# Layer-norm statistics of a fused transformer block: an aggregation instruction for seven small operations, epsilon on Pool, and stages moved to other slots

## The chip, the cores and the metric

The kernel runs on one core of a Trainium2 chip. The core has five engines with instruction streams of their own: PE (TensorE, matrix products and transposes, which write to the eight PSUM banks), DVE (VectorE), ACT (ScalarE), POOL (GpSimd) and SP (SyncE, which here only issues DMAs). They meet through semaphores. The metric is the time of one execution on the device, in microseconds (us); lower is better.

## What is computed

One transformer block over x of 8 rows x 512 tokens x 128 channels (a row is one element of the batch). The reference, cut to what matters:

```python
h = layernorm(x) * (1 + ca) + sa
q, k, v = rope(silu(h @ Wq)), rope(silu(h @ Wk)), h @ Wv        # 16 heads of 8
out = ((q @ k.T) * tril) @ v * sigmoid(h @ Wg1 @ Wg2)           # causal, no softmax
x = x + ga * (layernorm(out) * ln_w + ln_b) @ Wo                # x1
h = layernorm(x) * (1 + cb) + sb
z = layernorm(h) * ln1_w + ln1_b                                # inside the ffn
h = h + softmax(q2 @ k2.T / sqrt(8)) @ v2 @ w_proj              # q2, k2, v2 = z @ w_qkv
z = layernorm(h) * ln2_w + ln2_b
h = h + expert(z)            # one of 8 experts (128 -> 512 -> 128, gelu) for each token
x = x + gb * h
```

So each row of the batch has five layer norms: of x (LN_X), of the gated output of the causal attention (LN_ATTN), of x1 (LN_X1), of the modulated h (LN_H), and of h before the router (LN2, in the code the one with k=1). All statistics are of 128 channels for each token; the tokens of a row are four tiles of 128.

## The kernel before

**Slots.** Softmax attention is the long part: 16 heads x 4 tiles of queries give 64 tiles of scores (128 x 512) for a row. The scores are formed twice. In the first pass PE writes a tile to bank 0 or 1 (`max_scores`, L1137) and DVE takes the maximum of each query (`negmax`, L1518). In the second PE writes the transposed scores with the maximum already subtracted to bank 2 or 3 (`shifted_scores`, L1167), ACT takes the exponential (`exps`, L898), and PE multiplies four such tiles at a time with the values (`weighted_values`, L1183). Time is cut into slots: in each slot every engine issues its part of one tile of the first pass and of one of the second. The second pass runs `LAG_S2` = 25 slots behind the first, the products `LAG_PV` = 10 behind that. A new row begins every `PERIOD` = 72 slots, so that of 72 slots 64 carry a first-pass tile and 64 a second-pass tile. In the row's own count the first pass fills slots 0 to 63 and the second 25 to 88; the next row's slot 0 is slot 72. One turn of the loop covers slots 27 (`HEAD` = 64 + 25 + 10 - 72) to 98. There are eight rows; turns i = 1 to 5 are a hardware loop, the others are unrolled.

**Stages.** All else is put between the tiles. A stage is a generator that yields the slot at which it goes on; `Stage.go_on(slot)` lets it run until it yields a later slot. A number that is below the slot reached (`LN2_AT` = 21 behind `PROJ_AT` = 33, say) has no effect: the work follows at once. Each engine walks the same slots with its own part of each stage. In turn i they are `finish(i-1)` (last output of attention, projection, LN2, routing), `values(i)`, `branch(i+1)` (LN_X1, LN_H and the projections to q2 and k2), `outputs(i)`, and `inputs(i+2)` (LN_X, q, k, v, the causal attention in units from slot 71, LN_ATTN, output product, x1). Since every engine takes its instructions in order, one that waits holds up its later slots; and as scores have two banks, PE can be at most two tiles ahead of DVE in the first pass and of ACT in the second.

**One layer norm.** DVE runs `bn_stats` (L1320) over each of the four tiles, which leaves count, mean and variance sum of the even and of the odd channels; then seven operations on 128 x 4 numbers make mean and variance of them (L1326 to L1334), with a wait for their own completion (`settle`, L1314) ahead of the first, the fourth and the seventh. The last one adds epsilon, writes `vareps` and signals Pool. Pool's `rsqrt` raises `vareps` to the power -0.5 (L646) and multiplies it with minus the mean (L649); ACT then normalises four tiles (`normalize`, L798), mostly ahead of a transpose on PE (L961).

**Pool's order** in one turn: root of LN_X1, `modulate` (L683, L687: h from the normalised x1), root of LN2, `finish` (L707, L710: gated residual of the previous row), roots of LN_H and LN_X, `split`, `scatter`, `cross`, `rotate`, `query_blocks`, root of LN_ATTN. SP issues DMAs in a written order too; among them are the packed rows of q2 and k2 for each quarter of a row (L512, L516) and the shifts for the second pass (`send_shift`, L523).

After the eight rows, a last part (from about 850 us) sorts tokens by expert and runs the expert layers; it has no layer norm.

Of the kernel before, what the change touches and what calls it, by code (L numbers as in the profile page):

```python
# [23 lines left out]
ALU = mybir.AluOpType  # L24
# [3 lines left out]
P = 128  # L28
# [4 lines left out]
LNS = 4  # L33

DVE_STEPS = 71
# [10 lines left out]
PERIOD = 72  # L46
# [3 lines left out]
P_AT, PROJ_AT, LN2_AT, T2_AT, LOGITS_AT, ROUTE_AT, COUNT_AT = 30, 33, 21, 39, 41, 42, 46  # L50
VALUES_AT = 29

LN_X1_AT, LN_H_AT, T_H_AT, KEY_AT = 29, 37, 44, (47, 48)

LN_X_AT, T_X_AT, QKV_AT, GATE_AT, ROPE_AT, TURN_AT, T_QK_AT = 45, 51, (52, 54, 55, 56), 25, 45, 84, 66
UNITS_AT, ATTENDS_AT = (71, 73, 75, 77, 79, 81, 82, 85), (78, 82, 83, 87)
LN_ATTN_AT, T_ATTN_AT, OUT_AT, X1_AT = 89, 96, 98, 108
NORM_X_AT, NORM_ATTN_AT, NORM_X1_AT, NORM_H_AT, NORM2_AT = 48, 93, 33, 42, 37
# [89 lines left out]
def build(nc, a, out, scratch, slots):  # L148
# [8 lines left out]
    with ExitStack() as ctx:  # L157
# [31 lines left out]
        moments = sb("moments", [P, 2, 3, NT])  # L189
# [434 lines left out]
        def _(pool):  # L624
            nc.gpsimd.memset(minus_half[:, :], -0.5).then_inc(zeroed, 1)
            nc.gpsimd.memset(v_heads[:, :, :, :].rearrange("p a b c -> p (a b c)"), 0.0).then_inc(zeroed, 1)
            nc.gpsimd.memset(aux[:, 1, :], 0.0).then_inc(aux_ready, 1)
            nc.gpsimd.memset(vones[:, :, :, :].rearrange("p a b c -> p (a b c)"), 0.0).then_inc(zeroed, 1)
            pool.wait_ge(zeroed, 3)
# [92 lines left out]
            def softmax_row(before, after, ahead):  # L722
# [15 lines left out]
                if ahead is not None:  # L738
                    cross(ahead)
                    rotate(ahead)  # L740
                    for c in range(NT):
                        query_blocks(ahead, c)
                    rsqrt(var_ready, rstd_ready, ahead * LNS + LN_ATTN + 1)
# [8 lines left out]
            rsqrt(var_ready, rstd_ready, LN_ATTN + 1)  # L752
# [3 lines left out]
            with pool.Fori(1, B - 2) as i:  # L756
                roots[:] = [(i - 1) * (LNS + 1) + so_far, 0]
                softmax_row(i - 1, i + 1, i + 2)
                assert roots[1] == LNS + 1, roots
            roots[:] = [(B - 3) * (LNS + 1) + so_far, 0]  # L760
# [22 lines left out]
        def _(act):  # L783
# [18 lines left out]
            def inputs(row):  # L802
# [4 lines left out]
                if is_row(row, 0):  # L807
                    act.wait_ge(zeroed, 2)
# [136 lines left out]
        def _(pe):  # L945
# [60 lines left out]
            def inputs(row, core):  # L1006
# [16 lines left out]
                if is_row(row, 0):  # L1023
                    pe.wait_ge(prepared, PREPARED)
                    pe.wait_ge(zeroed, 4)
# [249 lines left out]
        def _(dve):  # L1275
# [40 lines left out]
            def variances(at, src, eps, signal, k=0):  # L1316
# [49 lines left out]
            def inputs(row):  # L1366
# [5 lines left out]
                yield from variances(LN_X_AT, x, EPS, var_ready)  # L1372
# [24 lines left out]
                yield from variances(LN_ATTN_AT, tiles(6), 4 * EPS, var_ready)  # L1397
# [246 lines left out]
```

## Time and profile before

| | us |
|---|---|
| median of 3 runs | 968.75 |
| lowest, highest | 968.21, 969.64 |
| the profiled execution, its own time | 969.27 |
| its span from first to last instruction | 967.4 |

| engine | busy us | share of the span |
|---|---|---|
| PE | 772.1 | 80% |
| DVE | 643.3 | 66% |
| ACT | 507.6 | 52% |
| POOL | 297.2 | 31% |

The profile is that of one execution. "Busy" is the time in which an engine has an instruction in execution; waits on semaphores are not in it. Busy time of PE is no measure of PE at its peak, since matrix products overlap. The granted clock of PE is given as a share of its full speed.

### The profile page before, as it was taken

To read this page: it belongs to the slowest core of one execution; us is meant where nothing else is said; L and a number is where in the kernel's file an instruction comes from. 1 tells how busy PE (TensorE), PEld (TensorE's weight loads), DVE (VectorE), ACT (ScalarE), POOL (GpSimd) and SP (SyncE) were. 2 spreads that over 40 slices of the span, in tenths; PEclk is the share of its full clock that TensorE was granted. 3 is DMA by queue.
4 is the path that set the end of the run, shared out by engine and by line. 5 is a ranking of instruction groups with operands and counts; after the bars stand their busy time and mean duration, and the time that the engine had idled before them with its cause. 6 is when DMAs were issued, how large, how long until landed. Compare 5 with 4: busy or idle time off the path is not lost.

```text
span 967.4 us, 16938 instructions
## 1 busy us (share of the span) xinstructions
PE 772.1 (80%) x4951; PEld 358.8 (37%) x5027; DVE 643.3 (66%) x1580; ACT 507.6 (52%) x1026; POOL 297.2 (31%) x317
## 2 busy tenths in 40 slices
PE   4635778897899789978997899799976889718996
PEld 1322342333333333433243333333332233217996
DVE  2433797488867986798679768967795487043453
ACT  2114028635763576357636763676365656615663
POOL 2523403402360236024503350335032002033564
PEclk9766799999899989999999999999999999958998
DMA  3204101301240125013300420042004201184441
GB/s 106 90 12 137 46 12 59 103 24 34 78 136 16 33 96 126 4 33 108 117 13 20 141 85 22 11 150 76 22 2 164 55 23 61 24 261 112 124 130 52
DMA packets 64906, 70.58 MB, mean 73 GB/s; under 512 B 8627, under 2 KB 56392, under 8 KB 64864
## 3 DMA queue, kind: packets, MB, share of 16 engines
q1 hardware_dynamic: 60960, 60.85, 21.6%
q0 software_dynamic: 3328, 8.41, 2.4%
q10 hardware_dynamic: 576, 0.79, 0.3%
q8 instruction: 22, 0.36, 0.2%
q14 instruction: 20, 0.16, 0.1%
HBM read 35.96 MB, written 23.84 MB: 62 GB/s over the span
## 4 chain that ended last, share of the span: by engine, by line
issue 33%; PE 28%; POOL 15%; DVE 11%; ACT 9%; another core or an unknown queue 1%; DMA 1%; POOLq 1%; SPq 1%; ACTq 0%; DVEq 0%
PE bank L1183 6%; PE bank L1137 5%; DVE negmax L1518 4%; PE bank L1167 4%; PE bank L977 4%; POOL out L774 4%; POOL rstd L646 3%; ACT exps L898 3%; POOL q_blocks L663 3%; PE bank L1020 2%; ACT norm L798 2%; PE bank L961 2%; PE bank L998 2%; DVE scores_m L1345 1%; DVE stats L1320 1%
## 5 line engine op out<-in xcount | busy, mean ns | idle before, releaser
L898 ACT ACTIVATE exps<-bank 128x512 f32<-128x512 f32 x512 | 292.4, 596 | 243.1 <-PE bank L1167 178.3
L1518 DVE TENSOR_REDUCE negmax<-bank 128x1 f32<-128x512 f32 x512 | 333.9, 683 | 94.9 <-PE bank L1137 85.6
L1137 PE MATMUL bank<-k_packed,q_pairs 128*128 128x512 bf16 x503 | 198.6, 399 | 52.5 <-DVE negmax L1518 45.9
L1167 PE MATMUL bank<-q_pairs,k_packed 128*128 128x512 bf16 x446 | 174.1, 392 | 28.7 <-ACT exps L898 18.3
L646 POOL TENSOR_TENSOR rstd<-vareps,minus_half 128x4 f32<-128x4 f32 x40 | 40.8, 1019 | 439.3 <-DVE vareps L1334 439.3
L1183 PE MATMUL bank<-exps,vones 128*32 128x512 f32 x1024 | 139.9, 617 | 5.8 <-ACT yT L903 5.3
L1137 PEld LDWEIGHTS bank<-k_packed,q_pairs 128*128 128x128 bf16 x512 | 49.5, 97 | 226.1 <-DVE negmax L1518 156.1
L1167 PEld LDWEIGHTS bank<-q_pairs,k_packed 128*128 128x128 bf16 x512 | 50.4, 101 | 131.7 <-ACT exps L898 85.0
L1345 DVE TENSOR_TENSOR scores_m<-bank,table 128x1024 f32<-128x1024 f32 x64 | 78.2, 1224 | 31.3 <-PE bank L977 30.8
L977 PE MATMUL bank<-q_blocks,kT 64*128 64x512 f32 x256 | 75.2, 671 | 7.0 <-DVE scores_m L1345 4.9
L663 POOL TENSOR_TENSOR q_blocks<-qT,table 128x1024 f32<-128x1024 f32 x32 | 59.7, 1896 | 20.8 <-ACT qT L825 20.8
L774 POOL DMA_INDIRECT out<-x,q_blocks x40 | 41.5, 1038 | 20.8 <-POOL pauses L639 18.5
L1249 PE MATMUL bank<-exps,yT 128*128 x320 | 43.9, 280 | 1.1 <-ACT yT L931 1.0
L1239 PE MATMUL bank<-vones,silu_qk 128*128 128x128 f32 x320 | 44.7, 285 | 0.0
L1429 DVE RECIPROCAL recip<-bank 128x16 f32<-128x16 f32 x32 | 8.0, 251 | 53.0 <-PE bank L1083 53.0
L961 PE MATMUL bank<-table,norm 128*128 128x128 f32 x96 | 17.9, 318 | 31.3 <-ACT norm L798 25.6
L1239 PEld LDWEIGHTS bank<-vones,silu_qk 128*128 128x128 f32 x320 | 40.5, 199 | 0.8 <-issue 0.4
L699 POOL TENSOR_TENSOR tanh_qk<-silu_qk,table 128x512 f32<-128x512 f32 x16 | 24.6, 1557 | 52.7 <-DVE silu_qk L1377 52.7
L798 ACT ACTIVATE norm<-x,offset,rstd 128x128 f32<-128x128 f32 x64 | 26.3, 482 | 26.0 <-POOL offset L649 26.0
L1249 PEld LDWEIGHTS bank<-exps,yT 128*128 128x128 f32 x320 | 39.0, 192 | 2.3 <-issue 2.1
L1586 DVE COPY silu_qk<-exps 128x512 f32 x40 | 17.1, 428 | 33.3 <-PE bank L1239 29.8
L889 ACT ACTIVATE shiftT<-bank 8x512 bf16<-8x512 f32 x32 | 18.4, 575 | 38.8 <-PE bank L1156 38.7
(165 smaller groups left out, 1038.5 us busy)
## 6 DMA issues: line engine op xcount, KB each, us to landing
k_packed<-packed_rows SPq DMA_DIRECT2D x32, 256.0 KB, 2.8
q_pairs<-packed_rows SPq DMA_DIRECT2D x128, 64.0 KB, 2.5
q_blocks<-slots SPq DMA_DIRECT2D x40, 192.5 KB, 2.4
packed_rows<-parts SPq DMA_DIRECT2D x24, 256.0 KB
packed_rows<-parts SPq DMA_DIRECT2D x8, 384.0 KB
packed_rows<-parts SPq DMA_DIRECT2D x24, 128.0 KB
x<-in_x SPq DMA_DIRECT2D x8, 256.0 KB, 2.9
rows<-modulation SPq DMA_DIRECT2D x8, 256.0 KB, 8.4
```

What stands on the lines that cost most here:

```text
L646: nc.gpsimd.tensor_tensor(rstd[:, k], vareps[:, k], minus_half[:, :], ALU.pow).then_inc(root_ready, 1)
L663: nc.gpsimd.tensor_tensor(q_blocks[:, c], qT[:, c * P:(c + 1) * P].unsqueeze(1) .broadcast_to([P, HEADS // 2, P]), const("half_mask").unsq ...
L774: pool.indirect_dma_start(out_rows, bass.IndirectOffsetOnAxis(ap=z_in[:, r, TOKEN].bitcast(U32), axis=0), y_tile[:, r % 4, :], None, bound ...
L898: nc.scalar.activation(exps[:, w % EXP_RING, j, :], bank[:, 2 + m % 2, :], ACT.Exp, scale=SCALE).then_inc(exp_ready, 1)
L977: last = mm(bank[:, b + half, :].rearrange("p (h n) -> p h n", n=P), tile(kT[on, :], c), q_blocks[on, c, HJ * n:HJ * (n + 1), :], start=Tr ...
L1137: mm(bank[:, a % 2, :], tile(q_pairs[:, g, j], t), k_part(g, j), start=True, stop=True)\
L1167: mm(bank[:, 2 + m % 2, :], tile(k_part(g, j), t), q_pairs[:, g, j], start=True, stop=True).then_inc(s2_mm, 1)
L1183: last = mm(bank[QR * j:QR * (j + 1), 4, on], vones[:, t, HJ * g + j, :], exps[:, w % EXP_RING, j, on], start=t == part == 0, stop=t == NT ...
L1239: last = mm(tile(bank[:, 2 + r % 2, :], t), tile(w1_tile[:, r % 2], t), zT[:, r % 2, :], start=True, stop=True)
L1249: last = mm(bank[:, 6 + r % 2, 0:P], tile(geluT[:, r % 2], t), w2[:, bass.ds(e, 1), t, :].rearrange("p a n -> p (a n)"), start=t == 0, sto ...
L1345: V.tensor_tensor(scores_m[:, c % 2].rearrange("p (a b) j n -> p b a j n", b=2)[:, n], bank[:, b:b + 2, :].rearrange("p a (j n) -> p a j n ...
L1518: V.tensor_reduce(negmax[:, g, j, t:t + 1], bank[:, a % 2, :], AX, ALU.max, negate=True)\
```

## The change

**Statistics.** On DVE the seven operations go. In their place stands one `bn_aggr` for each tile of tokens (four), which takes the six numbers of `bn_stats` and gives mean and variance. A `memset` of one column (`idle`) ahead of them carries the wait of the single `settle` that is left. DVE no longer negates the mean, nor adds epsilon.

**Pool.** `rsqrt` gets two operations on 128 x 4 numbers ahead of the power: variance plus epsilon (or four times it, for LN_ATTN), and the mean times -1. The product with the root follows as before. The constants that they need are set once, at the start.

**Slots.** `PERIOD` goes from 72 to 71, so a turn covers slots 28 to 98. In the loop these numbers of the stages have an effect: LN_X1 goes from slots 29 to 31 to slot 28 alone, the value product from 29 to 28, LN_X from 45 to 44, and the last attend of the causal attention and LN_ATTN from 87 and 89 to 88 and 90; ACT's `NORM_X1_AT` goes from 33 to 31. The other new numbers lie where the stage goes on at once either way.

```diff
-PERIOD = 72
+PERIOD = 71
...
-LN_X1_AT, LN_H_AT, T_H_AT, KEY_AT = 29, 37, 44, (47, 48)
+LN_X1_AT, LN_H_AT, T_H_AT, KEY_AT = 26, 37, 44, (47, 48)
...
-            def rsqrt(ready, done, count, k=0):
+            def rsqrt(ready, done, count, k=0, doubled=False):
 
                 pool.wait_ge(ready, count)
+                nc.gpsimd.tensor_tensor(vareps[:, k], moments[:, k, :, 1], epsilons[:, int(doubled), :], ALU.add)\
+                    .then_inc(root_ready, 1)
+                nc.gpsimd.tensor_tensor(offset[:, k], moments[:, k, :, 0], minus_one[:, :], ALU.mult)\
+                    .then_inc(root_ready, 1)
+                pool.wait_ge(root_ready, roots[0] + roots[1] + 1)
                 nc.gpsimd.tensor_tensor(rstd[:, k], vareps[:, k], minus_half[:, :], ALU.pow).then_inc(root_ready, 1)
-                roots[1] += 1
+                roots[1] += 3
                 pool.wait_ge(root_ready, roots[0] + roots[1])
-                nc.gpsimd.tensor_tensor(offset[:, k], moments[:, k, 0, :], rstd[:, k], ALU.mult).then_inc(done, 1)
+                nc.gpsimd.tensor_tensor(offset[:, k], offset[:, k], rstd[:, k], ALU.mult).then_inc(done, 1)
...
-                (mean_e, var_e), (mean_o, var_o) = ((stats[:, k, :, n], stats[:, k, :, n + 1]) for n in (1, 4))
-                mean, diff, var = (moments[:, k, n, :] for n in range(3))
-                step(V.tensor_tensor(mean, mean_e, mean_o, ALU.add))
-                step(V.tensor_tensor(diff, mean_e, mean_o, ALU.subtract))
-                step(V.tensor_tensor(var, var_e, var_o, ALU.add))
-                settle()
-                step(V.tensor_scalar(mean, mean, -0.5, None, ALU.mult))
-                step(V.tensor_tensor(diff, diff, diff, ALU.mult))
-                step(V.tensor_scalar(var, var, 1.0 / P, eps, ALU.mult, ALU.add))
-                settle()
-                V.scalar_tensor_tensor(vareps[:, k], diff, 0.25, var, ALU.mult, ALU.add).then_inc(signal, 1)
+                V.memset(idle[:, :], 0.0)
+                for t in range(NT):
+                    last = V.bn_aggr(moments[:, k, t, :], stats[:, k, t, :])
+                last.then_inc(signal, 1)
```

DVE in the loop, at LN2 (slot 34), before: the seven operations stand between `bn_stats` and the next maximum.

```order
L1446 TENSOR_TENSOR h_kept<-bank,h_kept 128x512
L1320 BN_STATS stats<-h_kept 128x6 x4
...
L1326 TENSOR_TENSOR moments<-stats 128x4
L1327 TENSOR_TENSOR moments<-stats 128x4
L1328 TENSOR_TENSOR moments<-stats 128x4
...
L1330 TENSOR_SCALAR moments<-moments 128x4
L1331 TENSOR_TENSOR moments<-moments 128x4
L1332 TENSOR_SCALAR moments<-moments 128x4
...
L1334 SCALAR_TENSOR_TENSOR vareps<-moments 128x4
...
L1518 TENSOR_REDUCE negmax<-bank 128x1
```

The same place in the changed kernel, whose line numbers are some lines higher (L1522 is the maximum):

```order
L1450 TENSOR_TENSOR h_kept<-bank,h_kept 128x512
L1331 BN_STATS stats<-h_kept 128x6 x4
...
L1335 MEMSET idle 128x1
L1337 BN_AGGR moments<-stats 128x2 x4
...
L1522 TENSOR_REDUCE negmax<-bank 128x1
```

Two groups of instructions stand where seven operations and two more waits stood; the maxima on either side are the same.

PE at the end of a turn, before: the transposes of the normalised attention output (L961 from `norm`, slot 96) stand one maximum tile ahead of the next row's first shifted scores (L1167, slot 97).

```order
L1183 MATMUL bank<-exps,vones 32x512 x4
...
L1137 MATMUL bank<-k_packed,q_pairs 128x512
L961 MATMUL bank<-table,norm 128x128 x4
...
L1137 MATMUL bank<-k_packed,q_pairs 128x512
...
L1167 MATMUL bank<-q_pairs,k_packed 128x512
...
L1083 MATMUL bank<-table,yT 128x128 x4
...
L1053 MATMUL bank<-attn_wo,pT 128x128 x4
```

In the changed kernel the transposes are L972 and the shifted scores L1178:

```order
L1194 MATMUL bank<-exps,vones 32x512 x4
...
L1148 MATMUL bank<-k_packed,q_pairs 128x512
L972 MATMUL bank<-table,norm 128x128 x4
...
L1178 MATMUL bank<-q_pairs,k_packed 128x512
...
L1148 MATMUL bank<-k_packed,q_pairs 128x512
...
L1094 MATMUL bank<-table,yT 128x128 x4
...
L1064 MATMUL bank<-attn_wo,pT 128x128 x4
```

The first shifted scores moved up one slot, to right behind the transposes; the transposes kept their slot, while the statistics that they depend on (LN_ATTN) are one slot later.

## Rows read from the trace of the kernel before

**Rows 1.** Stretches by engine: turn 0 (no finish stage), then turn 1.
```profile
core 0: us, PE busy (x) PEld busy (x) DVE busy (x) ACT busy (x) POOL busy (x), PEclk, DMA share, GB/s
139.92:228.91 88.99, 76.86 (x497) 28.89 (x505) 63.52 (x141) 53.88 (x111) 22.60 (x19) 1.00 0.19 60
228.91:324.26 95.35, 83.43 (x533) 33.79 (x542) 75.22 (x179) 56.38 (x117) 30.49 (x28) 0.96 0.22 67
```

**Rows 2.** The same view of parts of turn 2: slots 27 to 43.
```profile
325.70:336.40 10.70, 7.40 (x47) 3.98 (x46) 10.39 (x35) 7.33 (x16) 3.75 (x4) 1.00 0.08 25
336.40:345.20 8.80, 6.61 (x31) 2.72 (x33) 8.57 (x22) 4.95 (x10) 4.87 (x6) 0.81 0.01 1
```

**Rows 3.** Timeline (start, length, engine, line, operation): DVE and POOL at LN2, turn 2.
```profile
333.08 0.88 DVE L1320 BATCH_NORM_STATS2 stats<-h_kept 128x6 f32<-128x128 f32 x4
333.49 1.28 POOL L683 TENSOR_TENSOR h<-norm,mod_bc 128x512 f32<-128x512 f32 x1 [1.93 <-ACT norm L798]
333.99 0.79 DVE L1326 TENSOR_TENSOR moments<-stats 128x4 f32<-128x4 f32 x1
334.84 1.26 POOL L687 TENSOR_TENSOR h<-h,mod_bc 128x512 f32<-128x512 f32 x1
334.97 1.17 DVE L1330 TENSOR_SCALAR moments<-moments 128x4 f32<-128x4 f32 x1
336.31 0.16 DVE L1334 SCALAR_TENSOR_TENSOR vareps<-moments 128x4 f32<-128x4 f32 x1
```

**Rows 4.** Timeline: LN_H of turn 2, from its first small operation.
```profile
340.41 0.15 DVE L1326 TENSOR_TENSOR moments<-stats 128x4 f32<-128x4 f32 x1
341.80 1.19 POOL L710 TENSOR_TENSOR rows<-rows,x_kept 128x512 f32<-128x512 f32 x1
341.86 1.15 DVE L1331 TENSOR_TENSOR moments<-moments 128x4 f32<-128x4 f32 x1
343.13 0.16 DVE L1334 SCALAR_TENSOR_TENSOR vareps<-moments 128x4 f32<-128x4 f32 x1
```

**Rows 5.** Timeline: the seven operations at LN_H of turn 0, first, second and last.
```profile
153.18 0.15 DVE L1326 TENSOR_TENSOR moments<-stats 128x4 f32<-128x4 f32 x1
153.25 0.16 DVE L1327 TENSOR_TENSOR moments<-stats 128x4 f32<-128x4 f32 x1
...
153.87 0.16 DVE L1334 SCALAR_TENSOR_TENSOR vareps<-moments 128x4 f32<-128x4 f32 x1
```

**Rows 6.** Single lines over the run: count, shortest, median and longest in ns.
```profile
L1320 DVE BATCH_NORM_STATS2 stats<-h_kept x32: 275/277/295, 237.6 to 848.3; 128x6 f32<-128x128 f32 x32
L1304 DVE MEMSET y<- x1: 59/59/59, 12.5 to 12.5; 128x1 f32 x1
L649 POOL TENSOR_TENSOR offset<-moments,rstd x40: 198/200/207, 15.4 to 850.7; 128x4 f32<-128x4 f32 x40
```

**Rows 7.** Groups by line, DVE from 234 to 725 us: count | busy us, mean ns.
```profile
L1330 DVE TENSOR_SCALAR moments<-moments 128x4 f32<-128x4 f32 x28 | 13.5, 483 | 1.0
```

**Rows 8.** Timeline: PE and ACT behind LN2 of turn 2.
```profile
337.15 0.58 PE L1137 MATMUL bank<-k_packed,q_pairs 128*128 128x512 bf16 x1 [1.99 <-DVE negmax L1518]
338.19 0.60 ACT L898 ACTIVATE exps<-bank 128x512 f32<-128x512 f32 x1 [3.04 <-remote]
```

**Rows 9.** Timeline: end of turn 2, slots 88 to 97.
```profile
410.77 0.37 SPq L512 DMA_DIRECT2D k_packed<-packed_rows  x1
413.41 0.16 DVE L1334 SCALAR_TENSOR_TENSOR vareps<-moments 128x4 f32<-128x4 f32 x1
413.51 3.08 DVE L1518 TENSOR_REDUCE negmax<-bank 128x1 f32<-128x512 f32 x5
417.00 0.60 PE L961 MATMUL bank<-table,norm 128*128 128x128 f32 x4
417.20 1.94 DVE L1518 TENSOR_REDUCE negmax<-bank 128x1 f32<-128x512 f32 x3 [0.61 <-PE bank L1137]
417.65 0.38 PE L1167 MATMUL bank<-q_pairs,k_packed 128*128 128x512 bf16 x1
```

More of the change, by code:

```diff
@@ L33 @@
 LNS = 4
-DVE_STEPS = 71
+DVE_STEPS = 41
 LAG_S2 = 25
@@ L43 @@
 Y_AT = (57, 69, 98)
-PERIOD = 72
+PERIOD = 71
 HEAD = 64 + LAG_S2 + LAG_PV - PERIOD
 FIRST_HEAD = 32
-P_AT, PROJ_AT, LN2_AT, T2_AT, LOGITS_AT, ROUTE_AT, COUNT_AT = 30, 33, 21, 39, 41, 42, 46
-VALUES_AT = 29
-LN_X1_AT, LN_H_AT, T_H_AT, KEY_AT = 29, 37, 44, (47, 48)
[L55 to L58, printed above, removed]
+P_AT, PROJ_AT, LN2_AT, T2_AT, LOGITS_AT, ROUTE_AT, COUNT_AT = 30, 33, 14, 39, 41, 42, 46
+VALUES_AT = 16
+LN_X1_AT, LN_H_AT, T_H_AT, KEY_AT = 26, 37, 44, (47, 48)
+LN_X_AT, T_X_AT, QKV_AT, GATE_AT, ROPE_AT, TURN_AT, T_QK_AT = 44, 51, (52, 54, 55, 56), 21, 36, 87, 66
+UNITS_AT, ATTENDS_AT = (71, 73, 75, 77, 79, 81, 82, 85), (78, 82, 83, 88)
+LN_ATTN_AT, T_ATTN_AT, OUT_AT, X1_AT = 90, 96, 98, 112
+NORM_X_AT, NORM_ATTN_AT, NORM_X1_AT, NORM_H_AT, NORM2_AT = 48, 93, 31, 42, 37
 PIECES = 1
@@ L188, in build @@
         stats = sb("stats", [P, 2, NT, 6])
-        moments = sb("moments", [P, 2, 3, NT])
+        moments = sb("moments", [P, 2, NT, 2])
+        epsilons = sb("epsilons", [P, 2, NT])
+        minus_one = sb("minus_one", [P, NT])
+        idle = sb("idle", [P, 1])
         vareps = sb("vareps", [P, 2, NT])
@@ L625, in _ @@
             nc.gpsimd.memset(minus_half[:, :], -0.5).then_inc(zeroed, 1)
+            nc.gpsimd.memset(epsilons[:, 0, :], EPS).then_inc(zeroed, 1)
+            nc.gpsimd.memset(epsilons[:, 1, :], 4 * EPS).then_inc(zeroed, 1)
+            nc.gpsimd.memset(minus_one[:, :], -1.0).then_inc(zeroed, 1)
             nc.gpsimd.memset(v_heads[:, :, :, :].rearrange("p a b c -> p (a b c)"), 0.0).then_inc(zeroed, 1)
@@ L742, in softmax_row @@
                         query_blocks(ahead, c)
-                    rsqrt(var_ready, rstd_ready, ahead * LNS + LN_ATTN + 1)
+                    rsqrt(var_ready, rstd_ready, ahead * LNS + LN_ATTN + 1, 0, True)
             rsqrt(var_ready, rstd_ready, 1)
@@ L751, in _ @@
                 query_blocks(0, c)
-            rsqrt(var_ready, rstd_ready, LN_ATTN + 1)
+            rsqrt(var_ready, rstd_ready, LN_ATTN + 1, 0, True)
             softmax_row(None, 0, 1)
@@ L756, in _ @@
             with pool.Fori(1, B - 2) as i:
[L757 removed]
+                roots[:] = [(i - 1) * 3 * (LNS + 1) + so_far, 0]
                 softmax_row(i - 1, i + 1, i + 2)
[L759 to L760 removed]
+                assert roots[1] == 3 * (LNS + 1), roots
+            roots[:] = [(B - 3) * 3 * (LNS + 1) + so_far, 0]
             softmax_row(B - 3, B - 1, None)
@@ L1371, in inputs @@
                     dve.wait_ge(norm_ready, row * LNS)
-                yield from variances(LN_X_AT, x, EPS, var_ready)
+                yield from variances(LN_X_AT, x, var_ready)
                 for t in range(NT):
@@ L1395, in inputs @@
                 dve.wait_ge(attn_transposed, row + 1)
-                yield from variances(LN_ATTN_AT, tiles(6), 4 * EPS, var_ready)
+                yield from variances(LN_ATTN_AT, tiles(6), var_ready)
                 yield X1_AT
@@ L1410, in branch @@
                 dve.wait_ge(x1_ready, row + 1)
-                yield from variances(LN_X1_AT, x1, EPS, var_ready)
+                yield from variances(LN_X1_AT, x1, var_ready)
                 yield LN_H_AT
                 dve.wait_ge(h_ready, row + 1)
-                yield from variances(LN_H_AT, h, EPS, var_ready)
+                yield from variances(LN_H_AT, h, var_ready)
                 for part in range(2):
@@ L1448, in finish @@
                 dve.wait_ge(x2_ready, row + 1)
-                yield from variances(LN2_AT, h_kept, EPS, var2_ready, 1)
+                yield from variances(LN2_AT, h_kept, var2_ready, 1)
                 yield NORM2_AT
```

8 lines of the change are left out of this document (4 added, 4 removed).

## The prediction

> **What bounds the kernel now.** I read the stretches by engine first [rows 1]. Turn 1 takes 95.4 us, of which PE is busy for 83.4, DVE for 75.2, ACT for 56.4 and POOL for 30.5 us. No engine is full over the turn; what counts is which is full in which part. Between slots 27 and 43 [rows 2] it is DVE: 10.39 of 10.70 us, then 8.57 of 8.80, while PE has 7.40 and 6.61 us of work there and its granted clock drops to 0.81 in the second part. So in this stretch an operation less on DVE can shorten the turn.
>
> Then the timeline of that stretch. At LN2 [rows 3] the seven small operations run from 333.99 to 336.31 + 0.16 = 336.47, 2.48 us. At LN_H of the same turn [rows 4] it is 340.41 to 343.29, 2.88 us. The same seven in turn 0, which has no `finish` [rows 5], take 153.18 to 154.03, 0.85 us. The difference is in single operations: L1326 takes 0.79 us and L1330 1.17 us where Pool's L683 and L687 run beside them, and L1331 1.15 us beside Pool's second product of `finish`; each ends as the Pool operation ends (333.99 + 0.79 = 334.78, L683 ends at 334.77). So DVE is held by Pool, for 2.48 + 2.88 - 2 x 0.85 = 3.7 us a turn. While it is, PE has its two tiles out and waits (1.99 us), and ACT waits 3.04 us [rows 8]. `bn_stats` beside L683 is not held: the 32 over h_kept lie between 275 and 295 ns [rows 6], and four of them take 0.88 us with L683 starting in their middle [rows 3].
>
> **The change part by part.**
>
> *The new operations on DVE.* The trace shows no `bn_aggr`. From below I take the pace of small operations that need not wait for each other: L1326 and L1327 start 0.07 us apart and the last of the seven takes 0.16 us [rows 5]; with 59 ns for a memset of one column [rows 6] that is 0.06 + 3 x 0.07 + 0.16 = 0.43 us. From above four `bn_stats`, which read 128 numbers where `bn_aggr` reads six: 0.88 us [rows 3] + 0.06 = 0.94 us. I take 0.45 us, as six inputs are nearer to the small operations. Against an undisturbed 0.85 us each layer norm then saves DVE 0.40 us (at the upper bound it costs 0.09 more). The Trainium skill, "VectorE: DVE Perf Modes", section "The DRAIN you can't avoid", says that the next operation does not start until the pipe is empty; by that, four aggregations would take 0.06 + 4 x 0.16 = 0.70 us as an estimate, and the time below would be about 4 us higher (0.25 us x 28 layer norms x 0.54). The row speaks against it: operations of 0.15 us start 0.07 us apart.
>
> *The holding.* `bn_aggr` has one input in SBUF like `bn_stats`, and I take it that it is not held either. Turns 1 to 6 have both `modulate` and `finish`, so there are six times two held stretches: 3.7 us x 6 = 22 us of DVE time. The row of L1330 over these turns bears it out: 28 of it have a mean of 483 ns, where the small operations of turn 0 take 0.15 to 0.16 us, so this line alone loses (483 - 160) x 28 = 9 us [rows 5, 7]. The six turns hold 28 layer norms (the last lacks LN_X and LN_ATTN), so the plain saving is 28 x 0.40 = 11 us more: 33 us of DVE work in all, 5.7 us in a full turn.
>
> *What of it shortens the turn.* Turn 1 against turn 0 [rows 1] shows what DVE time is worth: with `finish` and its holding DVE is busy for 75.22 - 63.52 = 11.7 us more, and the turn is 95.35 - 88.99 = 6.36 us longer. That is 0.54 us of time for each us of DVE work (PE got 6.6 us more work too, so this is not DVE's alone). 33 x 0.54 = **17.9 us**, 3.1 us in a full turn. The upper end is 1 for 1, because DVE has no idle time to speak of in slots 27 to 43: 33 us.
>
> *The clock.* PE idles 2 us behind LN2, and in the part that follows its granted clock is 0.81 [rows 2, 8]. Its 6.61 us of busy time there would be 5.4 us at full clock. If the stall shrinks the drop should go, at least in part. Most of those 1.2 us would now lie beside DVE's work; I take a quarter, 0.3 us a turn, **1.8 us**.
>
> *The other layer norms.* Forty in all, 28 in the six turns. The four of turn 0 save 4 x 0.40 x 0.54 = **0.9 us**. The last eight lie in the start or the end, on chains of latency, where 0.40 us less on DVE meets 0.45 us more on Pool: nothing.
>
> *Pool.* Two more operations of 128 x 4 stand ahead of each power; the one of this kind takes 200 ns [rows 6]. With some 25 ns between two of them the root comes 0.45 us later after the statistics are there. Pool is busy for 30 of 95 us, so its time is covered; its latency is not always. LN2's root is behind `modulate`, which still ends at 336.10 in the old timing, and LN_H's root behind the two operations of `finish`, so the statistics that are now ready earlier will wait for Pool there. That is one reason to stay with 0.54. If Pool's order keeps ACT waiting at the normalisation of h, up to 1 us a turn of the gain is lost.
>
> *One slot less, and the moved stages.* No work goes; one first-pass tile moves into the stretch without maxima, where DVE idles, and one second-pass tile into the stretch without exponentials. Against that stands the end of the turn [rows 9]. The statistics of LN_ATTN end at 413.57 and PE's transposes start at 417.00: 3.43 us by way of Pool and ACT. Five maxima of 0.62 us lay beside it (3.08 us), and DVE idled 0.61 us. With LN_ATTN a slot later and the transposes at slot 96 as before, four maxima (2.5 us) stand beside 3.43 + 0.45 = 3.9 us, so about 1 us more idles. A slot that carries both tiles costs no less than a maximum of 0.62 us on DVE and at most the mean of 95.4 / 72 = 1.3 us. Between -0.4 and +0.7 us a turn; I take 0. LN_X1 all in slot 28 sets Pool and ACT going two maxima earlier, and DVE then does 0.88 + 0.45 us in one piece, during which PE has two tiles out: nothing either way.
>
> The sum is 17.9 + 1.8 + 0.9 = 20.6 us, and 969.3 - 20.6 = 948.7 us against the profiled execution. Its own time lies 0.5 us over the median of 968.75, so I predict **948.2 us**.
>
> **The rivals.**
>
> *DVE bounds slots 27 to 43 alone, and the saving comes in full.* For it: DVE idles 0.3 and 0.2 us there. Against it: Pool's order and PE's 7.4 us of 10.7. Then 33 + 1.8 + 1.6 for turn 0 = 36 us go: 932 us. Chance 0.12.
>
> *The aggregation is held by Pool as well, or it costs as much as the seven.* Each is one input and one output, but so is L1330 (a scalar operation on SBUF), and that one was held for 1.17 us, so one input alone does not protect. If held, only the plain saving remains: 32 x 0.40 x 0.54 = 6.9 us, 962 us. If it is not held but at the upper bound of 0.94 us, (22 - 28 x 0.09) x 0.54 = 10.5 us go: 958 us. Chance 0.12. The Trainium skill, "SBUF — State Buffer", section "Who interferes with whom", names copy, cast and scalar operations as the one-input operations that can take the port pair shared with GpSimd, and lets the others with one SBUF input go free; L1330 at 1.17 us and `bn_stats` at 295 ns at most fit that, and by it the held case falls away.
>
> *Both, or what is won on DVE is lost to Pool's 0.45 us.* 967 to 970 us. Chance 0.03.
>
> *Slower: the end of the turn becomes a stall.* At slot 96 PE waits in order for the normalised attention output and, behind it, for the shifts of the second pass, whose DMAs queue on SP behind the load that begins at 410.77; from there to the first shifted scores at 417.65 it is 6.9 us [rows 9], now with a slot less. The price: 1 us for the chain above, up to 1.3 us for the transfer, and if PE stands still for 2 us the clock may fall as it does behind LN2, another 1.2 us: 3.5 us at each of the six turns' ends with a next row (0 to 5), 21 us, and once more at the first row's, 24.5: 972 us. It decides from 20.6 / 7 = 2.9 us for each such place. Against it: the old idle time there is 0.61 us, and the two waits overlap. Chance 0.05.
>
> *The forecast*, 940 to 956 us: 0.68.
>
> **How the numbers follow.** The range takes the forecast and both neighbours, 931 to 962 us; left out are the slower case, no change, and the outer parts of the neighbours, under 2 in 10. 0.2% of this time, 1.9 us, is about what a measurement can tell from no change. Faster by more: 0.68 + 0.12 + 0.12 = 0.92. Within: 0.03. Slower: 0.05.
>
> **What the profile after would show.** At LN2 and LN_H the time from the memset to the end of the last aggregation is 0.4 to 0.5 us with Pool's large operations running beside it; 2 us there means it is held, 0.9 that it is dear. A turn takes 92.0 us where it took 95.4 [rows 1]. The granted clock of the part behind LN2 is above 0.81. DVE is busy for about 5.7 us less a turn. PE idles behind the transposes of slot 96 for about 1 us; much more says that the slots were the wrong part. The prediction fails low if turns come near 89 us, where DVE's time counts in full, and high if ACT waits for Pool's root of h for more than 1 us.

## The result, and the profile after

The changed kernel takes 963.75 us (median of 7 runs, 959.59 to 965.68) beside 969.62 us for the kernel before on the same chip: a ratio of 0.9939, 95% interval 0.9919 to 0.9958. Faster, by 6 us where 20.6 were forecast, and above the range of 931 to 962 us. The profiled execution took 964.63 us.

The page of the changed kernel, to be read against the table of before (PE 772.1, DVE 643.3, POOL 297.2 us):

```profile
span 962.8 us, 16991 instructions
...
PE 782.7 (81%) x5026; PEld 363.0 (38%) x5027; DVE 609.2 (63%) x1500; ACT 506.9 (53%) x1026; POOL 309.7 (32%) x400
...
q14 instruction: 39, 0.32, 0.1%
```

DVE has 34 us less to do; the forecast had 33 us in the six full turns. PE's 10 us more is no finding: the trace of before lacks 75 of PE's records (4951 where this one has 5026 for the same matrix products), most of them of the shifted scores, and the mean granted clock of the two is nearly the same (0.934 before, 0.932 after). The kernel e6 below, which has all records and no stall, has PE busy for 772.4 us. The last line is from the part on DMA queues: the queue that brings in DVE's instructions moved 39 packets, 0.32 MB, so 8 KB each. Before it was 20 packets and 0.16 MB. (That the queue is DVE's is read from its count, which goes with edits of DVE's instructions alone, as e2 and e6 below.)

The same stretches by engine as in [rows 1], turns 0 to 3 of the changed kernel:

```profile
141.98:229.18 87.20, 78.11 (x507) 29.02 (x506) 62.54 (x134) 53.57 (x111) 23.85 (x27) 1.00 0.19 61
229.18:319.84 90.66, 82.51 (x543) 33.41 (x542) 69.93 (x169) 56.38 (x117) 31.94 (x38) 1.00 0.23 70
319.84:415.85 96.01, 84.49 (x543) 34.79 (x542) 70.10 (x169) 56.29 (x117) 31.80 (x38) 0.96 0.23 66
415.85:511.64 95.79, 84.34 (x543) 34.59 (x542) 70.11 (x168) 56.29 (x117) 31.84 (x38) 0.96 0.22 66
```

Turn 1 is 4.7 us shorter than before (90.66 against 95.35), more than the 3.4 forecast. Turns 2 to 5, with the same work, take 95.6 to 96.0 us: 0.9 us more than before on average (383.2 against 379.7 us for the four). So the change did what it should, and from turn 2 on something takes all of it back. It shows at the start of each of these turns. Timeline of DVE, turn 2 (in brackets the idle time before and what ended it; "issue" means that the engine waited for nothing that the profile shows):

```profile
319.84 0.69 DVE L1405 TENSOR_TENSOR silu_qk<-bank,mod_bc 128x512 f32<-128x512 f32 x1 [0.60 <-PE bank L1064]
320.65 0.69 DVE L1410 TENSOR_TENSOR x<-silu_qk,x 128x512 f32<-128x512 f32 x1
323.72 0.49 DVE L1331 BATCH_NORM_STATS2 stats<-x 128x6 f32<-128x128 f32 x2 [2.38 <-issue]
326.07 0.49 DVE L1331 BATCH_NORM_STATS2 stats<-x 128x6 f32<-128x128 f32 x2 [1.87 <-issue]
...
329.43 0.63 PE L1148 MATMUL bank<-k_packed,q_pairs 128*128 128x512 bf16 x1
```

DVE stands still twice, 4.2 us in all: ahead of the four independent `bn_stats` of LN_X1 and in the middle of them. The tile that they read was finished at 321.34, before either wait was over, and the profile shows nothing else that they waited for. PE then waits 5.40 us for DVE's maximum and ACT 6.50 us for PE, and PE comes back with 0.63 us for each matrix product of this size (the last row, from PE's timeline), where it otherwise takes 0.38; its granted clock between 321 and 332 us is 0.73 in the mean. The same pair of waits stands at 419.8, 515.5 and 611.3 us, so there is one pair in each of turns 2 to 5. The kernel before has no wait of DVE on "issue" between 100 and 850 us.

Turns 1 to 5 are the hardware loop, so turns 2 to 5 are the four that begin with a jump back. Over these four turns the queue of DVE's instructions moves 20 packets in the changed kernel and none before. Of the five of turn 2 one falls between 319 and 322 us and two between 324 and 327, about the two waits; the other two fall between 340 and 410 us, where DVE does not wait for "issue". From the view of the DMA queues, 315 to 700 us, changed kernel:

```profile
q14 instruction: 20, 0.16, 0.2%
```

The statistics themselves came out as described. LN2 of turn 2, beside Pool's second product of `modulate` (the place of [rows 3]), DVE and Pool:

```profile
334.07 0.87 DVE L1331 BATCH_NORM_STATS2 stats<-h_kept 128x6 f32<-128x128 f32 x4
334.99 0.18 DVE L1337 BATCH_NORM_AGGREGATE moments<-stats 128x2 f32<-128x6 f32 x1
335.08 0.28 DVE L1337 BATCH_NORM_AGGREGATE moments<-stats 128x2 f32<-128x6 f32 x3
335.28 1.85 DVE L1522 TENSOR_REDUCE negmax<-bank 128x1 f32<-128x512 f32 x3
...
333.88 1.27 POOL L698 TENSOR_TENSOR h<-h,mod_bc 128x512 f32<-128x512 f32 x1
335.44 0.20 POOL L652 TENSOR_TENSOR vareps<-moments,epsilons 128x4 f32<-128x4 f32 x1 [0.29 <-DVE moments L1337]
335.59 0.20 POOL L654 TENSOR_TENSOR offset<-moments,minus_one 128x4 f32<-128x4 f32 x1
335.74 1.02 POOL L657 TENSOR_TENSOR rstd<-vareps,minus_half 128x4 f32<-128x4 f32 x1
```

From the end of `bn_stats` to the next maximum it is 0.34 us, where the seven took 2.48; the four aggregations take 0.37 us from the first start to the last end. L698 runs until 335.15 and holds none of it. At LN_H of the same turn Pool's first product of `finish` (338.94 to 340.12) lies beside all four:

```profile
338.94 1.18 POOL L718 TENSOR_TENSOR rows<-h_kept,rows 128x512 f32<-128x512 f32 x1 [1.90 <-ACT rows L809]
339.10 0.17 DVE L1337 BATCH_NORM_AGGREGATE moments<-stats 128x2 f32<-128x6 f32 x1
339.19 0.28 DVE L1337 BATCH_NORM_AGGREGATE moments<-stats 128x2 f32<-128x6 f32 x3
```

Over the whole run the aggregations stay within 179 ns (count, shortest, median, longest in ns):

```profile
L1337 DVE BATCH_NORM_AGGREGATE moments<-stats x160: 146/149/179, 13.2 to 845.2; 128x2 f32<-128x6 f32 x160
```

### The profile page after: what moved, and what is told of

It is laid out like the page before. It is cut to its first block, busy times and chain, and to the rows that moved or that the text cites. A ratio compares the mean times of both kernels' runs of the same rounds, so it can differ in the third digit from the quotient of the medians.

```text
span 962.8 us, 16991 instructions
## 1 busy us (share of the span) xinstructions
PE 782.7 (81%) x5026; PEld 363.0 (38%) x5027; DVE 609.2 (63%) x1500; ACT 506.9 (53%) x1026; POOL 309.7 (32%) x400
## 4 chain that ended last, share of the span: by engine, by line
PE 30%; issue 28%; POOL 14%; ACT 14%; DVE 9%; DMA 1%; SPq 1%; POOLq 1%; ACTq 1%; DVEq 0%
PE bank L1194 6%; PE bank L1178 5%; PE bank L1148 5%; ACT norm L809 5%; POOL out L785 4%; POOL q_blocks L674 3%; ACT exps L909 3%; DVE negmax L1522 3%; PE bank L972 3%; PE bank L988 3%; PE bank L1031 2%; POOL rstd L657 2%; DVE stats L1331 2%; PE bank L1009 1%; ACT pT L803 1%
## 5 line engine op out<-in xcount | busy, mean ns | idle before, releaser
L1522 DVE TENSOR_REDUCE negmax<-bank 128x1 f32<-128x512 f32 x512 | 334.2, 682 | 106.7 <-PE bank L1148 105.6
L1148 PE MATMUL bank<-k_packed,q_pairs 128*128 128x512 bf16 x512 | 202.9, 399 | 41.0 <-DVE negmax L1522 38.4
L1178 PE MATMUL bank<-q_pairs,k_packed 128*128 128x512 bf16 x512 | 198.4, 392 | 21.2 <-DMA q_pairs<-shiftT 9.7
L652 POOL TENSOR_TENSOR vareps<-moments,epsilons 128x4 f32<-128x4 f32 x40 | 8.3, 207 | 416.5 <-DVE moments L1337 416.4
L1194 PE MATMUL bank<-exps,vones 128*32 128x512 f32 x1024 | 137.0, 608 | 5.3 <-ACT yT L914 5.3
L1178 PEld LDWEIGHTS bank<-q_pairs,k_packed 128*128 128x128 bf16 x512 | 50.5, 101 | 131.5 <-ACT exps L909 80.7
L785 POOL DMA_INDIRECT out<-x,q_blocks x40 | 41.6, 1041 | 20.6 <-POOL pauses L645 18.3
L972 PE MATMUL bank<-table,norm 128*128 128x128 f32 x96 | 17.4, 309 | 34.1 <-ACT norm L809 28.5
L1194 PEld LDWEIGHTS bank<-exps,vones 128*32 128x32 f32 x1024 | 20.7, 108 | 43.8 <-issue 25.8
```

Of the source, the lines that this page charges most:

```text
L785: pool.indirect_dma_start(out_rows, bass.IndirectOffsetOnAxis(ap=z_in[:, r, TOKEN].bitcast(U32), axis=0), y_tile[:, r % 4, :], None, bound ...
L1148: mm(bank[:, a % 2, :], tile(q_pairs[:, g, j], t), k_part(g, j), start=True, stop=True)\
L1178: mm(bank[:, 2 + m % 2, :], tile(k_part(g, j), t), q_pairs[:, g, j], start=True, stop=True).then_inc(s2_mm, 1)
L1194: last = mm(bank[QR * j:QR * (j + 1), 4, on], vones[:, t, HJ * g + j, :], exps[:, w % EXP_RING, j, on], start=t == part == 0, stop=t == NT ...
L1522: V.tensor_reduce(negmax[:, g, j, t:t + 1], bank[:, a % 2, :], AX, ALU.max, negate=True)\
```

## The experiments

The theory after the first look: **placement**. DVE's instructions arrive in pieces, and those of the loop stay at hand only if they lie in few enough of them. In the built programs the loop is instructions 338 to 649 of DVE before and 319 to 610 after. The second wait of turn 2, between the second and the third `bn_stats`, falls between instructions 321 and 322. 8 KB for a packet would be 128 instructions if one has 64 bytes (the size that follows from the Trainium skill, "Runtime: NRT & Kernel Launch", section "Instruction fetch mechanics", which gives 32 KiB for 512). With a border ahead of 322 the next ones are ahead of 450, 578 and 706. The old loop lies in three pieces, 322 to 705. The new one is shorter, but starts three instructions ahead of the border and touches four. Rival theories: the shorter period starves the start of a turn; or Pool's larger share; or the new operations.

**e1: 20 memsets of one column at DVE's start**, which do nothing but push the loop behind the border.

```diff
+        pads_of = sb("pads_of", [P, 20])
...
             V = nc.vector
+            for n in range(20):
+                V.memset(pads_of[:, n:n + 1], 0.0)
             dve.wait_ge(silu_c, 1)
```

> The changed kernel with 20 more one-column memsets on DVE at the very start, where DVE waits anyway; nothing else is touched. They only move DVE's later instructions 20 places down. Theory P (placement): in the changed kernel DVE stands still for 2.4 and 1.8 us at the start of turns 2 to 5 because the loop's jump back leads to instructions that have to be fetched again, since the loop of 292 instructions begins 3 before the end of one fetched piece of 128 and so touches four pieces; 20 places further it touches three. Then both stalls are gone, queue q14 moves about 20 packets and not 39, turns take 90.5 us and not 95.8, and the time is 963.8 - 4 x 5.3 = 943 us. Theory S (slots): the stalls are a wait that the new slots bring (LN_X1 whole in slot 28, behind x1); then the time stays at 963 to 965 us with the stalls in place.

Measured 943.42 us (941.44 to 944.96), ratio to before 0.9738 (0.9721 to 0.9754). Twenty useless instructions make the changed kernel 20 us faster. The queue moves 19 packets, DVE has no such wait in the loop, and turns 1 to 5 are alike (turns 2 and 3 shown):

```profile
320.25:410.97 90.72, 82.50 (x543) 33.41 (x542) 69.89 (x168) 56.39 (x117) 31.79 (x38) 1.00 0.22 69
410.97:501.70 90.73, 82.48 (x543) 33.42 (x542) 69.91 (x168) 56.38 (x117) 31.80 (x38) 1.00 0.22 69
```

**e2: 2 memsets** in the same place; the loop still starts ahead of the border.

> As e1_pad20 with 2 memsets and not 20. By theory P the loop then begins 1 instruction before the end of its piece and still touches four: the stalls stay, one of them now one instruction into the loop, q14 still moves 39 packets, 963 to 965 us. A theory that more DVE instructions in the start or a slightly later DVE help in themselves gives something between 943 and 964. Theory S: 963 to 965 us as well.

Measured 963.21 us, ratio 0.9954 (0.9939 to 0.9969): as the changed kernel. The stall is there. The loop's first instruction is now 321 and its first `bn_stats` 322, and the wait is now one, ahead of all four `bn_stats`, so it stayed at the border:

```profile
324.52 0.87 DVE L1334 BATCH_NORM_STATS2 stats<-x 128x6 f32<-128x128 f32 x4 [4.85 <-issue]
```

**e6: 4 memsets**, the pair to it.

> The changed kernel with 4 memsets of one column at DVE's start. Placement theory: the loop starts 3 instructions before a border of pieces of 128 in the changed kernel; with 2 memsets it still starts before it (963.2 us measured), with 4 it starts behind it. So this one has no stall of DVE at the backward jumps, turns of 90.7 us and 943 us, from two instructions more than e2. If the gain of e1 came from the amount of padding at the start (20 memsets shift the first phases of the engines against each other), 4 behaves as 2 did: 963 us.

Measured 941.51 us (940.32 to 943.71), ratio 0.9744 (0.9724 to 0.9765). Two instructions more than e2, and 22 us go. The start of turn 2 is now without a gap:

```profile
319.82 0.69 DVE L1413 TENSOR_TENSOR x<-silu_qk,x 128x512 f32<-128x512 f32 x1
320.55 0.87 DVE L1334 BATCH_NORM_STATS2 stats<-x 128x6 f32<-128x128 f32 x4
321.46 0.18 DVE L1340 BATCH_NORM_AGGREGATE moments<-stats 128x2 f32<-128x6 f32 x1
```

**e9: 98 memsets**, stated from the other end of the window: the loop now starts behind the border but ends at 708, three behind the one ahead of 706.

> The changed kernel with 98 memsets of one column at DVE's start. Placement theory, stated now for the other end of the window: the loop of 292 instructions starts 3 before a border of pieces of 128 in the changed kernel, and its last one lies 288 behind that border, so with 4 to 95 more it fits in three pieces; with 98 its end falls 3 behind the next border but two, it touches four pieces again, and the stalls come back: two <-issue waits of about 2 us each at each of the four backward jumps, about 39 packets of DVE's instruction queue in place of 19, turns 2 to 5 of 95 to 96 us, the kernel 960 to 966 us. If the gain of e1 and e6 came from anything else that padding does (a later start of DVE, other addresses), 98 behaves as 20 does: 941 to 944 us, plus up to the 5.8 us that the memsets take.

Measured 957.01 us (956.54 to 960.0), ratio 0.9884 (0.9858 to 0.9909): the stall is back, with 40 packets, at the four jumps and nowhere else in the loop. It came cheaper than I had written, one wait of 3.0 us instead of two of 2, and turns of 94.7 us, so the time lies 3 us below what was stated.

```profile
323.57 0.87 DVE L1334 BATCH_NORM_STATS2 stats<-x 128x6 f32<-128x128 f32 x4 [3.00 <-issue]
...
318.71:413.44 94.73, 83.43 (x543) 33.99 (x542) 69.94 (x169) 56.40 (x117) 31.78 (x38) 0.98 0.21 67
```

**e3: the kernel before with 60 memsets**: the old loop would end at 709.

> The kernel before with 60 such memsets at DVE's start (3.6 us of DVE time, beside 4.7 us in which it waits there). By theory P its loop of 312 instructions, which began 16 into a piece, now begins 76 into one and ends beyond the third: four pieces, the same stalls of some 4 to 5 us at four turns, q14 rises by 12 to 20 packets, 968.8 + 4 x 4.7 = 985 to 990 us. Theory S: no stall, 968 to 970 us.

Measured 984.86 us (981.71 to 985.29), ratio 1.0162 (1.014 to 1.0184). So the stall can be given to the kernel before as well; it needs neither the aggregation nor the shorter period nor Pool's larger share. 40 packets again. Below are the wait, which stands once in each of turns 2 to 5, and turn 2, which took 95.4 us before:

```profile
327.47 0.69 DVE L1521 TENSOR_REDUCE negmax<-bank 128x1 f32<-128x512 f32 x1 [2.65 <-issue]
...
323.31:422.01 98.70, 85.88 (x543) 34.59 (x542) 75.48 (x179) 56.38 (x117) 30.38 (x28) 0.95 0.20 64
```

That settles placement as the cause. The other runs price the parts of the change with the stall out of the way.

**e4: the new statistics with the old slot table** and a period of 72, 20 memsets.

```diff
-PERIOD = 71
+PERIOD = 72
...
-LN_X1_AT, LN_H_AT, T_H_AT, KEY_AT = 26, 37, 44, (47, 48)
+LN_X1_AT, LN_H_AT, T_H_AT, KEY_AT = 29, 37, 44, (47, 48)
```
(and the other numbers of the stages as they were before)

> The new statistics (aggregation, epsilon on Pool) with the slots and the period of 72 of before, and 20 memsets at DVE's start, so that the loop lies where it lay before. It parts the two halves of the change. By the terms of the prediction the statistics give 20.6 us alone and the slots nothing: 948 us here and the same in e1_pad20. If the slots are worth something the two differ: by turn 1 of the changed kernel, 90.7 us against 95.4 with a predicted 92.0 from the statistics alone, the slots would be worth 1.3 us a turn, and this run gives 950 against 943 us. No stall at turns 2 to 5 in either theory P (aligned) or S (old slots).

Measured 954.1 us (949.51 to 955.92), ratio 0.9849 (0.9818 to 0.988), above both values written. In the profiled execution (952.72 us) turns 1 to 5 take 91.9 to 92.0 us, all but turn 2, the first shown:

```profile
319.63:416.35 96.72, 87.11 (x543) 35.20 (x542) 69.54 (x168) 56.50 (x117) 31.72 (x38) 0.93 0.21 65
416.35:508.36 92.01, 81.75 (x543) 33.36 (x542) 69.39 (x169) 56.51 (x117) 31.73 (x38) 1.00 0.22 68
```

In turn 2 there is no wait on "issue". The granted clock is 1.00 until 334 us and 0.50, half of full speed, from there to 344. Up to the fall the timeline of PE agrees with that of turn 3 to a hundredth of a microsecond, also in the wait of 1.82 us that ends at 334.73, and in turn 3 the clock did not fall. That one drop costs 4.7 us.

**e5: the new slots alone**, with the seven operations of before. Its loop is instructions 339 to 650: one later than before, not 20 as the expectation says, and behind the border all the same.

```diff
-PERIOD = 72
+PERIOD = 71
```
(and the numbers of the stages as in the change)

> The kernel before with the new slot table and the period of 71, and the old seven small operations; its loop on DVE starts 20 instructions later than before's, well inside a piece, so no stall of DVE at a backward jump is expected by the placement theory. If the slots are worth 1.3 us a turn on their own, as between e4 and e1 (92.0 and 90.7 us), turns take 94.1 us where they took 95.4, and the time is 968 - 6 x 1.3 = 960 us. If the new table only pays with the shorter statistics (LN_X1 in one slot, LN2 seven slots earlier), turns stay at 95.4 us and the time at 966 to 970. If the prediction was right that the slots give nothing, the same 966 to 970.

Measured 964.1 us (962.19 to 965.72), ratio 0.9964 (0.9951 to 0.9977): between the 960 and the 966 to 970 written. Its turns alternate: 93.4 us with the clock at 1.00, 94.6 with it at 0.98, 94.1 in the mean of turns 1 to 5. The same five take 95.0 in the mean in the kernel before, so with the old statistics the slots are worth 0.9 us a turn, not 1.3. The pair also prices the clock: a turn in which it falls to a mean of 0.98 is 1.2 us longer.

**e8: 72 slots with the new table**, otherwise e1. (`PERIOD = 72`.)

> e1 with 72 slots a turn in place of 71, all stages at the new table's slots. The prediction put the slot saved at -0.4 to +0.7 us a turn and took 0. If the missing slot is what gives the 1.3 us a turn between e4 and e1, turns here take 92.0 us and the kernel 951 to 954 us. If it is the table (LN2 seven slots earlier, values at 16, LN_X1 at 26), turns stay near 90.7 us and the kernel at 943 to 945 us.

Measured 940.68 us (939.77 to 942.84), ratio 0.9731 (0.9709 to 0.9754), turns of 90.37 us. Neither of the two values that I had written for the turn: the slot that the change saves costs 0.35 us a turn (90.72 against 90.37), and the table is worth 1.6 (92.0 against 90.4). With 72 slots a turn begins at slot 27, and LN_X1 and the value product stand there.

**e12: 73 slots.** (`PERIOD = 73`.)

> e8 with 73 slots a turn. 71 gave 90.7 us a turn and 72 gave 90.4. If the wait behind slot 96 is what a slot covers (the chain from LN_ATTN's statistics to PE's transposes), another slot takes another 0.3 us off a turn: 90.1 us and 939 us. If 72 covered it already, a slot more only puts one more tile back into the stretches that are full: turns of 90.4 to 91.5 us and 941 to 948 us.

Measured 944.56 us (944.09 to 945.89), ratio 0.975 (0.9729 to 0.9771), turns of 90.75 us. So by its turns 72 is the best of the three with this table; the intervals of the ratios overlap.

**e11: e8 with `LN2_AT` back at 21 and `VALUES_AT` back at 29.**

> e8 (new table, 72 slots) with LN2 back at slot 21 and the values back at 29, where they stood before; all other stages at the new slots. Between e4 and e8 the table gave 92.0 - 90.4 = 1.6 us a turn. If it is these two moves (LN2 out of the stretch where x1, h and the first maxima compete), turns come back to about 91.9 us and the kernel to 951 to 954 us. If it is LN_X1, the gate, the rotation and LN_X, turns stay at 90.4 to 90.7 us and the kernel at 941 to 943 us.

Measured 940.52 us (939.37 to 943.36), ratio 0.9713 (0.9688 to 0.9738), turns of 90.6 us. The expectation speaks of LN2 seven slots earlier; as stated ahead of the prediction, that number has no effect, since LN2 follows the projection at once. What was undone is the value product alone, from slot 27 back to 29 (in the built programs nothing else of the loop differs), and it is worth 0.2 us a turn. The rest of the 1.6 us lies in LN_X1 (from slots 29 to 31 into one), LN_X, the last attend and LN_ATTN; the runs do not separate these.

**e7: two more `bn_stats` in each layer norm**, into a spare tile, otherwise e1: what a us of DVE work that nothing holds up is worth.

```diff
                 V.memset(idle[:, :], 0.0)
+                for t in range(2):
+                    V.bn_stats(again[:, t, :], src[:, t, :])
```

> e1 (20 memsets at the start, 943.4 us) with two more bn_stats in each layer norm, into a spare tile, ahead of the aggregations: 2 x 0.22 = 0.44 us more work on DVE for each layer norm, five in a turn, 2.2 us. By the prediction's rate of 0.54 us of time for each us of DVE work the turn gets 1.2 us longer, 91.9 us, and with turn 0 and the last (32 layer norms in all, 14 us of work) the kernel 7.6 us: 951 us. If DVE bounds these stretches alone, 1 for 1: turns of 92.9 us and 957 us. If what counted was only the holding beside Pool, work without it is nearly free: turns under 91.1 us and 945 us.

Measured 949.65 us (946.82 to 950.64), ratio 0.9811 (0.9787 to 0.9835).

```profile
325.11:416.64 91.53, 82.67 (x543) 33.39 (x542) 71.57 (x178) 56.38 (x117) 31.79 (x38) 1.00 0.22 68
```

Against e1 DVE is busy for 1.68 us more (71.57 - 69.89; the added operations overlap with their neighbours, so it is less than the 2.2 written) and the turn is 0.81 us longer: 0.48 us for each us.

**e10: two more operations of 128 x 4 on Pool ahead of each root**, otherwise e1: the change's addition to Pool once again.

```diff
                 pool.wait_ge(ready, count)
+                for n in range(2):
+                    nc.gpsimd.tensor_tensor(twice[:, n], moments[:, k, :, n], minus_one[:, :], ALU.mult)
```

> e1 with two more operations of 128 x 4 on Pool ahead of each root, into a spare tile: what the change added to Pool, once again. From the trace after the change each such operation comes 0.15 us behind the one before, so each root comes 0.3 us later. The prediction took Pool's added latency as covered in the full turns: then turns stay at 90.7 us and the kernel at 943 to 944 us. If the root is on the path at h and at the attention's layer norm (ACT waits for it 3.1 us in a turn of e1), each of the five of a turn costs its 0.3 us: 1.5 us a turn, 92.2 us, and the kernel 953 us with the start and the end.

Measured 948.59 us (948.15 to 949.99), ratio 0.979 (0.9768 to 0.9811).

```profile
412.34:503.79 91.45, 82.64 (x543) 33.41 (x542) 69.92 (x168) 56.51 (x117) 33.26 (x48) 1.00 0.22 69
```

0.72 us a turn (91.44 against 90.72), for five times 0.3 us of latency: about half of it is on the path.

The turns in one view (us; the turns are of the profiled executions):

| kernel | loop on DVE, instructions | packets | turn 1 | turns 2 to 5 | median |
|---|---|---|---|---|---|
| before | 338 to 649 | 20 | 95.35 | 94.5 to 95.4 | 969.62 |
| after | 319 to 610 | 39 | 90.66 | 95.6 to 96.0 | 963.75 |
| e2, 2 memsets | 321 to 612 | 39 | 90.62 | 95.8 to 96.3 | 963.21 |
| e6, 4 memsets | 323 to 614 | 19 | 90.62 | 90.7 | 941.51 |
| e1, 20 memsets | 339 to 630 | 19 | 90.65 | 90.7 | 943.42 |
| e9, 98 memsets | 417 to 708 | 40 | 90.65 | 94.7 to 95.3 | 957.01 |
| e3, before with 60 | 398 to 709 | 40 | 95.28 | 97.5 to 101.0 | 984.86 |
| e4, statistics alone | 338 to 629 | 20 | 91.91 | 92.0, one 96.7 | 954.1 |
| e8, 72 slots | 338 to 628 | 19 | 90.28 | 90.4 | 940.68 |

The remaining kernels have their loops between 337 and 660, 19 or 20 packets, and no wait of DVE on "issue" in the loop. The kernel before took 967.6 to 969.6 us beside these runs. e6, e8 and e11 (941.5, 940.7 and 940.5 us) cannot be told apart by their times; by the ratios they beat the kernel before by 2.6 to 2.9% and the changed one by about 2%.

## Why the prediction was wrong

**The step that failed** is the count of turns: the working priced DVE's instructions by their time only, and took the saving of one turn six times, as if a jump back to the loop's start cost nothing. The change takes 20 instructions out of the loop and also takes some out ahead of it, so that the loop starts at 319 where it started at 338, across a border. That costs a stall of 4.2 us of DVE at each of the four jumps back, with PE's clock behind it some 5.1 us a turn (95.8 against 90.7 us), 20.3 us in the four turns (383.2 in the changed kernel against 362.9 in e6, which differs by four memsets alone). The medians of these two lie 22.2 us apart, of which 2.0 us are a difference that the kernel before shows too between the two sets of runs (969.6 and 967.6). The rival that ends slower (the end of the turn) came near in its size, 3.5 us at each border of two turns, but not in place or mechanism: at the end of the turn DVE idles little more than forecast (below).

**The statistics, 17.9 us: right in size, in part by luck.** e4 has turns of 91.9 to 92.0 us where its clock holds, and the forecast, with 0.3 us of clock, said 92.0. The parts are others. The kernel before took 95.0 us a turn in the mean, so 3.0 us went. As an estimate from the runs, 5.8 us less on DVE at e7's 0.48 give 2.8, a turn without a fall of the clock 1.2 (e5), and Pool takes back 0.7 (e10): 3.3 us. The clock was taken too low and Pool's cost was left out, and the two nearly cancel. In time e4 lies 14.0 us below the kernel before, where the whole sum had 20.6; 4.7 us of the profiled execution are the one fall of the clock.

- *Price of the aggregation.* Forecast 0.43 to 0.94 us, taken 0.45; measured 0.37 from the first start to the last end, 0.34 from `bn_stats` to the next maximum, a little below the lower bound. The 0.70 us that the prediction estimates from the Trainium skill, "VectorE: DVE Perf Modes", section "The DRAIN you can't avoid", did not come: the same section adds that a next operation which is not held starts earlier, and four of 0.15 us in 0.37 us agree with that.
- *Not held by Pool.* Right: 179 ns at most in 160, at LN_H of turn 2 with L718 running beside all four. What the Trainium skill, "SBUF — State Buffer", section "Who interferes with whom", says of one-input operations other than copy, cast and scalar ones agrees.
- *DVE's time.* Forecast 5.7 us less in a turn; measured 5.8 with the old slots (75.22 to 69.39, e4) and 5.3 with the new ones (69.93).
- *The rate of 0.54.* e7 gives 0.48 on the shorter turn, from another kind of work. Near, and 1 for 1 is excluded for such work.

**The clock, 1.8 us: right in kind, too small.** In e6 the granted clock is 1.00 over turns 1 to 5, also behind LN2, where [rows 2] had 0.81; in the kernel before it is 0.96 to 0.98 over these turns. A fall costs 1.2 us between e5's turns and 4.7 us in e4, against 0.3 us a turn in the sum.

**Pool, nothing: mis-sized.** It was called covered, with up to 1 us a turn at risk. By e10 two such operations more cost 0.72 us a turn. The root comes 0.3 us later, not 0.45: the operations start 0.15 us apart, and the 25 ns between two of them that the prediction added stand in no row. That the change's own two cost as much as e10's is likely but was not measured.

**The slots, nothing: the moved stages mis-sized.** I had -0.4 to +0.7 us a turn for the missing slot, taken as 0, and 0 for the moved stages. The end of the turn came much as described, though the chain from LN_ATTN's statistics to PE's transposes did not grow to 3.9 us (408.98 to 412.34, 3.36): where [rows 9] had 0.61 us of idle time behind the transposes, the changed kernel has 0.61 + 0.82, and 0.60 more ahead of x1 (shown at its start above), 1.4 us more where I wrote about 1. End of turn 2, DVE:

```profile
411.95 0.69 DVE L1522 TENSOR_REDUCE negmax<-bank 128x1 f32<-128x512 f32 x1 [0.61 <-PE bank L1148]
413.47 1.29 DVE L1522 TENSOR_REDUCE negmax<-bank 128x1 f32<-128x512 f32 x2 [0.82 <-PE bank L1148]
```

With 72 slots (e8) the last of these waits is gone and the second is 0.61, and the missing slot in sum costs 0.35 us, inside the bounds. The moved stages save 1.6 us, which "nothing either way" missed. Together 1.3 us a turn, which is the 92.0 to 90.7 between e4 and e1; with the old statistics it is 0.9 (e5).

**Start, turn 0, end.** Turn 0 saves 1.8 us (88.99 to 87.20) for 0.9 forecast. The stretch behind the last mark (from turn 6 on) takes 3.7 us less, mostly that turn.

In all: without the stall the change is worth 26 us (941.5 against 967.6), 5 more than forecast; with it, 6. The halves alone gave 14.0 (e4) and 3.5 us (e5), less than the 26 together. Both still have turns in which the clock falls, and e6 has none in turns 1 to 5; that this is the whole of the difference is not shown.

## What to carry to other kernels

A loop that is written out over hundreds of instructions has a position in the instruction stream as well as a length, and an edit that shortens it can push it over a border. When the first turn of a loop is fast and the later ones are slow with the same instructions, look at the start of the turn for idle time that nothing in the profile ends, and at the packets of that engine's instruction queue; then shift the loop by a few instructions ahead of it before judging the edit. Price a change in a slot table by a run with it alone: here the table gave 1.6 us a turn where nothing was forecast, and the slot that was saved cost 0.35.

## What the runs showed of the hardware

DVE's instructions come in packets of 8 KB (39 packets, 0.32 MB). Loops of 291 to 312 instructions moved at most one packet in turns 2 to 5 while they lay within 323 to 660, and fetched five packets a turn when they started at 319 or 321 or ended at 708 or 709. The lower border is shown to the instruction, ahead of 322; the upper one lies ahead of one of the instructions 661 to 708, and 706, three times 128 further than 322, is inferred. The waits of DVE at such a jump add up to 2.6 to 4.9 us, and the turns are 4.1 to 5.3 us longer in the mean (e3 and e9 at the lower end, after and e2 at the upper). Why the far end is cheaper is open. The Trainium skill, "Runtime: NRT & Kernel Launch", section "Instruction fetch mechanics", has the mechanism, a jump whose target is outside what is at hand must wait for a fetch; it speaks of blocks of 256 instructions and two of them at hand. The packets here and the two ends fit pieces of 128 and three of them. Why three, when four would fill the size that the page names, the runs do not show; one piece being refilled ahead would explain it, which was not tested.

The aggregation is not held by Pool's products of two inputs beside it (0.17 and 0.28 us at 339.1 beside L718), where the small operations of before were held for up to 1.17 us [rows 3].

The granted clock can fall or not fall after the same sequence of matrix products: in e4 it fell from 1.00 to 0.50 in one turn that agrees with the next to a hundredth of a microsecond up to that point.
